# Bucket one-hots of a segment sum in single-column comparisons shared by two engines, and other generation sizes, in a four-layer graph network kernel

## The chip, the cores and the metric

The kernel runs on one core of a Trainium2 chip. The metric is the device time of one execution in microseconds (us). An execution drives TensorE (PE, matmuls; PEld is its weight load), VectorE (DVE), ScalarE (ACT), GpSimd (POOL) and SyncE (SP, which only issues transfers). DMAs are issued by SP, ACT and POOL.

## The reference

A graph with 6250 nodes (64 features) and 200,000 edges passes through four layers, each a layer norm, a relu and a graph operation whose result is added to x. The last one is what is changed here:

```python
seg = edge_index[0]                                   # src of each edge
sums = segment_sum(edge_attr, seg, num_segments=n)    # edge_attr: 200000 x 48
cnt = segment_sum(ones, seg, num_segments=n)
v_e = sums / maximum(cnt, 1.0)[:, None]
comb = concatenate([x, v_e, u[batch]], axis=1)
h = relu(comb @ W1 + b1); h = relu(h @ W2 + b2)
return h @ W3 + b3
```

## The kernel before

**Sorting the edges.** The edges are cut into 49 blocks of 4096 (the last has 3392). Each edge row becomes three bf16 parts of its 48 attributes, a one and a key (the node's place within its bucket of 128 nodes, 1 to 128). GpSimd scatters these rows into 49 buckets in DRAM (`l3_sorted`), 128 rows per indirect DMA, 32 DMAs per block (L737; 27 for the last). Two blocks are scattered early (L719), the other 47 from the middle of the execution on, beside the message passing of the second and third layer, so that the scatter of block 46 to 48 falls into the sum described next.

**Splitting a block** is done ahead of its scatter by ACT and DVE in three steps (`split_high`, `split_middle`, `split_low`, L863 to L892; DVE's part is `split_less`, L1296). There are three row buffers, so `split_high(m)` waits until block m-3 of the 47 has been scattered (L869). The steps are dealt out by hand over the phases of the kernel (`PHASES`, `step_at`); 25 of them lie in the first generation of the sum, about one per two buckets, behind the bucket's own work on ACT and on DVE. The last `split_high` (m = 46) stands behind bucket 42 and waits for the 46th block of the 49.

**The sum.** Each bucket has room for three generations of rows: the first takes what the first `GEN_END[0]` = 36 blocks bring, the second what comes up to block 44, the third the rest. So a generation can be summed as soon as its blocks are scattered. The room is 26, 7 and 4 chunks of 128 rows (`CAPC`). The sum runs over the 3 x 49 buckets n in order. For each bucket:

- SP loads its rows into one of three buffers (`sorted_in`, L615), as soon as the sum of bucket n-3 is done (L613); ahead of each generation it waits for the scatters of its blocks (L609).
- A one-hot matrix of 128 x 128 per chunk (`node_hot`, two buffers) is made from the keys. First generation: DVE copies the keys to f32 (L1720), compares 17 columns one by one with a row of 1 to 128 (L1723, `tensor_scalar`, f16 to bf16); ACT makes the other 9 as relu(1 - |key - row|), one Abs per column (L1007) and one Relu over all (L1009). Second and third generation: DVE alone, one `tensor_tensor` over all columns with both operands broadcast (L1726).
- PE sums the bucket with one matmul per chunk into one of three banks (L2117); it waits for the load, the one-hots and, in the first generation, for ACT's part (L2109 to L2114).
- DVE takes the sum of bucket n-1 out (`node_out`, L1735 to L1740) behind the one-hots of bucket n, and waits for PE there.

In the third generation, every four buckets form a batch of the three dense layers (`mlp_turn`, `mlp_first`, `mlp_second`, `mlp_third`, one after each bucket's sum on PE; relus on ACT, L991 and L997; copies and the result on DVE, L1700 and L1706). There are 12 batches and a short last one.

Of the kernel before, what the change touches and what calls it, by code (L numbers as in the profile page):

```python
# [11 lines left out]
P = 128  # L12
# [31 lines left out]
SB_K = 32  # L44
SB = P * SB_K
NSB = E // SB
GEN_END = (36, 44, NSB + 1)
REST_K = (E - NSB * SB) // P
REST_TAIL = E - NSB * SB - REST_K * P
REST_DMAS = REST_K + 1  # L50
NBK = SRC_T
GENS = 3
CAPC = (26, 7, 4)
CAP = [c * P for c in CAPC]
ROWS_ALL = NBK * sum(CAP)
FRONT = 8192
ONE, KEY = 3 * D48, 3 * D48 + 1
WL = 3 * D48 + 2
ACT_HOTS = 9
PHASES = ((26, 16), (26, 18), (26, 16), (13, 8), (26, 13), (26, 16), (13, 8), (26, 15), (49, 25), (49, 0))  # L60
AGG_PHASE, DENSE_PHASE, SUM_PHASE = (0, 1, 2, 4, 5, 7), (3, 6), (8, 9)
BLK = 8
# [54 lines left out]
def build(nc, A, out):  # L117
    f32, f16, bf16, i32, i16, f8 = mybir.dt.float32, mybir.dt.float16, mybir.dt.bfloat16, mybir.dt.int32, mybir.dt.int16, mybir.dt.float8e4
    ALU, ACT, AX = mybir.AluOpType, mybir.ActivationFunctionType, mybir.AxisListType
    ctx = ExitStack()  # L120
    with ctx:
# [163 lines left out]
        io256 = sb("io256", [P, 2 * P], f16)  # L285
# [56 lines left out]
        def s(name):  # L342
            if name not in S:
                S[name] = sem(name)
            return S[name]
# [406 lines left out]
        def _(act):  # L752
# [61 lines left out]
            for pair in range(PAIRS):  # L814
                t = 2 * pair
# [78 lines left out]
            def split_step(phase, slot, parts):  # L894

                blk, part = divmod(step_at.get((phase, slot), -1), 3)
                if (phase, slot) in step_at and part in parts:
                    if part == 0:
                        split_middle(blk + 2)
                    elif part == 1:  # L900
                        split_low(blk + 2)
                    elif blk + 2 < NSB - EARLY:
                        split_high(blk + 3)
# [93 lines left out]
                act.activation(mlp_h2[:, 0:n], bank[5][:, 0:n], ACT.Relu, bias=m_b2[:]).then_inc(s("dense_relu"), 1)  # L997

            with act.If(flag2):
                for t in range(NBK):  # L1000
                    first = CAPC[0] - ACT_HOTS
                    hots = node_hot[t % 2][:, first:CAPC[0], :]
                    act.wait_ge(s("node_key"), t + 1)
                    act.wait_ge(s("node_mm"), t + 1)
                    act.sem_inc(s("turn"), 1)
                    for k in range(ACT_HOTS):
                        ins = act.activation(hots[:, k, :], io256[:, 0:P], ACT.Abs, bias=node_keys[t % 2][:, first + k:first + k + 1], scale=-1.0)  # L1007
                    ch.link(ins)
                    act.activation(hots, hots, ACT.Relu, bias=ones[:, 0:1], scale=-1.0).then_inc(s("act_hot"), 1)  # L1009
                    split_step(SUM_PHASE[0], t, (0, 1, 2))  # L1010
                for n in range(NBK, (GENS - 1) * NBK):
                    split_step(SUM_PHASE[n // NBK], n % NBK, (0, 1, 2))
                act.wait_ge(s("node_hot"), (GENS - 1) * NBK + 1)
                for t in range(NBK):
                    if t % BT == 3 and t > BT:
                        mlp_relu1(t // BT - 1)
                    if t % BT == 0 and t >= 2 * BT:
                        mlp_relu2(t // BT - 2)
                    if t % BT == 1:
                        mlp_h(t // BT)  # L1020
                mlp_h(NB - 1)
                mlp_relu1(NB - 2)
                mlp_relu2(NB - 2)
                mlp_relu1(NB - 1)
                mlp_relu2(NB - 1)
# [9 lines left out]
        def _(v):  # L1035
# [673 lines left out]
            with v.If(flag2):  # L1709
                chains.append(fast)  # L1710

                def node_hots(gen, n):

                    slot, q, keys = n % 3, n % 2, sorted_in[n % 3][:, 0:CAPC[gen], KEY:WL]
                    v.wait_ge(s(f"sorted_in{slot}"), n // 3 * 16 + 16)
                    v.wait_ge(s("node_mm"), n + 1)
                    if gen == 0:
                        if n >= 2:
                            v.wait_ge(s("act_hot"), n - 1)
                        v.tensor_copy(node_keys[q][:], keys.rearrange("p k a -> p (k a)")).then_inc(s("node_key"), 1)  # L1720
                        v.wait_ge(s("node_key"), n + 1)
                        for k in range(CAPC[0] - ACT_HOTS):
                            ins = v.tensor_scalar(node_hot[q][:, k, :], io256[:, 0:P], node_keys[q][:, k:k + 1], None, ALU.is_equal)  # L1723
                        ins.then_inc(s("node_hot"), 1)
                    else:
                        v.tensor_tensor(node_hot[q][:, 0:CAPC[gen], :], io256[:, 0:P].unsqueeze(1).to_broadcast([P, CAPC[gen], P]),  # L1726
                                        keys.to_broadcast([P, CAPC[gen], P]), ALU.is_equal).then_inc(s("node_hot"), 1)

                def node_out(gen, n):

                    t, slot = n - gen * NBK, n % 3
                    v.wait_ge(s("node_mm"), n + 3)
                    parts = bank[slot][:, 0:3 * D48].rearrange("p (m d) -> p d m", m=3)
                    if gen == 0:
                        v.tensor_reduce(U[:, t, 0:D48], parts, axis=AX.X, op=ALU.add)  # L1735
                        v.tensor_copy(cnt[:, t:t + 1], bank[slot][:, ONE:KEY]).then_inc(s("node_read"), 1)
                    else:
                        link(v.tensor_reduce(later_sum[n % 2], parts, axis=AX.X, op=ALU.add))
                        v.tensor_tensor(U[:, t, 0:D48], U[:, t, 0:D48], later_sum[n % 2], ALU.add)
                        v.tensor_scalar(cnt[:, t:t + 1], bank[slot][:, ONE:KEY], cnt[:, t:t + 1], 1.0 if gen == GENS - 1 else 0.0, ALU.add, ALU.max).then_inc(s("node_read"), 1)  # L1740

                for n in range((GENS - 1) * NBK):
                    node_hots(n // NBK, n)
                    if n:
                        node_out((n - 1) // NBK, n - 1)
                    if n % NBK == 0 and n:
                        v.wait_ge(s("node_read"), n)
                    split_step(SUM_PHASE[n // NBK], n % NBK)
                for t in range(NBK):
                    n = (GENS - 1) * NBK + t  # L1750
                    node_hots(GENS - 1, n)
                    node_out((n - 1) // NBK, n - 1)
                    if t == 0:
                        v.wait_ge(s("node_read"), n)
                    if t % BT == 0 and t:
                        v.wait_ge(s("node_read"), n)
                        mlp_edges(t // BT - 1, U)
                    if t % BT == 1 and t > BT:
                        mlp_turned(t // BT - 1)
                    if t % BT == 0 and t > BT:  # L1760
                        mlp_result(t // BT - 2)
                node_out(GENS - 1, GENS * NBK - 1)
                v.wait_ge(s("node_read"), GENS * NBK)
                mlp_edges(NB - 1, U)
                mlp_turned(NB - 2)
                mlp_turned(NB - 1)
                mlp_result(NB - 2)
                mlp_result(NB - 1)
                chains.pop()
# [12 lines left out]
        def _(pe):  # L1782
# [323 lines left out]
            with pe.If(flag2):  # L2106
                def node_sums(gen, n):

                    pe.wait_ge(s(f"sorted_in{n % 3}"), n // 3 * 16 + 16)  # L2109
                    pe.wait_ge(s("node_hot"), n + 1)  # L2110
                    if gen == 0:
                        pe.wait_ge(s("act_hot"), n + 1)
                    if n >= 3:
                        pe.wait_ge(s("node_read"), n - 2)  # L2114
                    pe.sem_inc(s("turn"), 1)
                    for k in range(CAPC[gen]):
                        ins = pe.matmul(bank[n % 3][:, 0:KEY], node_hot[n % 2][:, k, :], sorted_in[n % 3][:, k, 0:KEY],  # L2117
                                        start=k == 0, stop=k == CAPC[gen] - 1)
                    ins.then_inc(s("node_mm"), 1)

                for n in range((GENS - 1) * NBK):
                    node_sums(n // NBK, n)
                for t in range(NBK):
                    node_sums(GENS - 1, (GENS - 1) * NBK + t)
                    b = t // BT - 1
                    if b >= 0:
                        (mlp_turn, mlp_first, mlp_second, mlp_third)[t % BT](b)
                mlp_first(NB - 2)
                mlp_turn(NB - 1)
                mlp_second(NB - 2)  # L2130
                mlp_third(NB - 2)
                mlp_first(NB - 1)
                mlp_second(NB - 1)
                mlp_third(NB - 1)
# [29 lines left out]
```

## Time and profile before

| | |
|---|---|
| time, median of 3 runs | 4293.2 us (4284.37 to 4298.82) |
| the profiled execution's own time | 4296.52 us |
| span of its profile | 4294.8 us |
| mean granted TensorE clock | 0.827 of full speed |
| busy: PE, DVE, ACT, POOL | 67%, 65%, 35%, 72% of the span |

Times in the rows below are counted from the start of the span. Busy time is the union of an engine's instructions; a row of the timeline may merge several instructions (x9). "issue" is waiting that the profile shows no cause of.

### The profile page before, as it was taken

What the parts mean: (1) busy time and instruction counts of PE and PEld (TensorE: products, weight loads), DVE (VectorE), ACT (ScalarE), POOL (GpSimd) and SP (SyncE); (2) the same over time, 40 slices, a digit from 0 to 9 for tenths busy, and PEclk for the clock granted to TensorE, in tenths of its full rate; (3) what the DMA queues carried; (4) which work ended last, traced back from release to release, by engine and by line L of the source; (5) the groups of instructions that cost most, each with busy time, mean ns of one, the idle gap of its engine ahead of it and who ended that gap; (6) DMA issues with size and microseconds to landing.
All of it is one profiled execution on the core that took longest, in us unless ns stands there. A gap on an engine that the chain in (4) does not pass through costs nothing.

```text
span 4294.8 us, 78563 instructions
## 1 busy us (share of the span) xinstructions
PE 2870.4 (67%) x18300; PEld 1679.0 (39%) x18301; DVE 2770.4 (65%) x9841; ACT 1514.7 (35%) x3742; POOL 3077.9 (72%) x3186
## 2 busy tenths in 40 slices
PE   6477777777777777777717694485768559434457
PEld 2244444444444444444403342242334334234334
DVE  6799898998998989889853311513332232476586
ACT  4244444444444444344421221132122222178701
POOL 2577777777777777777777777777777777777760
PEclk9799899998999999889858896795888759767756
DMA  8544444444444444444327694491677518556452
GB/s 255 181 103 108 112 102 106 108 107 105 108 105 108 102 107 112 101 105 108 79 72 276 239 328 163 152 331 51 221 262 277 206 51 298 181 174 214 163 144 71
DMA packets 675892, 665.50 MB, mean 155 GB/s; under 512 B 527973, under 2 KB 549843, under 8 KB 675763
## 3 DMA queue, kind: packets, MB, share of 16 engines
q1 hardware_dynamic: 358419, 476.35, 33.9%
q0 software_dynamic: 100064, 110.65, 12.0%
q10 hardware_dynamic: 217280, 77.10, 7.1%
q8 instruction: 42, 0.69, 0.1%
q14 instruction: 87, 0.71, 0.1%
HBM read 465.01 MB, written 195.49 MB: 154 GB/s over the span
## 4 chain that ended last, share of the span: by engine, by line
POOL 34%; issue 11%; PE 2%; DVE 2%; ACT 1%; DMA 0%; POOLq 0%; DVEq 0%; ACTq 0%; SPq 0%
POOL l_sorted L737 32%; POOL l_sorted L719 1%; PE bank L1998 1%; PE bank L2095 1%; PE bank L2089 0%; PE bank L2103 0%; DVE hid_T L1726 0%; ACT arena L997 0%; ACT arena L991 0%; POOL ld_all L711 0%; DVE arena L1700 0%; ACT bank L860 0%; PE bank L2055 0%; ACT arena L861 0%; DVE work L1316 0%
## 5 line engine op out<-in xcount | busy, mean ns | idle before, releaser
L711 POOL DMA_INDIRECT ld_all<-rel_table,rel_and_z x1564 | 1493.3, 955 | 504.1 <-issue 406.6
L737 POOL DMA_INDIRECT l_sorted<-arena,l_pos x1499 | 1487.7, 992 | 461.3 <-issue 456.3
L1910 PE MATMUL bank<-hid_T 128*128 128x400 f16 x2346 | 847.4, 361 | 504.4 <-DVE arena L1431 436.0
L1911 PE MATMUL bank<-hid_T 128*128 128x384 f16 x2346 | 830.4, 354 | 0.0
L1422 DVE TENSOR_SCALAR hid_T<-count_key,hid_T 128x400 f16<-128x400 int16 x2346 | 634.8, 337 | 18.5 <-PE bank L1915 12.0
L804 ACT CAST ld_all<-bank 128x400 fp8e4<-128x400 f32 x391 | 192.4, 492 | 1123.0 <-DMA adjacency<-ld_all 860.7
L1910 PEld LDWEIGHTS bank<-hid_T 128*128 x2346 | 239.1, 102 | 741.0 <-issue 585.5
L1998 PE MATMUL bank<-ld_all 128*128 128x512 fp8e4 (+1 forms) x1950 | 427.4, 378 | 76.1 <-DVEq L1334 73.8
L1915 PE MATMUL bank<-ld_all,arena 128*32 x4692 | 430.3, 234 | 0.1
L1998 PE MATMUL bank<-rel_and_z,ld_all 128*128 128x512 fp8e4 (+1 forms) x1872 | 394.3, 367 | 1.6 <-DMA rel_and_z<-adjacency 1.5
L1915 PEld LDWEIGHTS bank<-ld_all,arena 128*32 128x32 f32 x4692 | 321.2, 113 | 173.0 <-issue 128.4
L1349 DVE COPY accT<-bank 128x512 f32<-128x512 f32 (+1 forms) x78 | 51.2, 656 | 487.1 <-PE bank L1998 482.1
L1396 DVE TENSOR_SCALAR hid_T<-io,arena 128x256 f16<-128x256 f16 x1564 | 357.6, 303 | 0.1
L1998 PEld LDWEIGHTS bank<-ld_all 128*128 128x128 f16 x1950 | 189.2, 102 | 288.4 <-issue 101.2
L1911 PEld LDWEIGHTS bank<-hid_T 128*128 x2346 | 240.6, 103 | 131.7 <-issue 48.0
L2117 PE MATMUL bank<-ld_all,hid_T 128*128 128x145 bf16 x1217 | 141.3, 292 | 207.0 <-issue 83.2
L1998 PEld LDWEIGHTS bank<-rel_and_z,ld_all 128*128 128x128 f16 x1872 | 177.4, 98 | 206.3 <-issue 2.5
L807 ACT ACTIVATE ld_all<-bank,minus_max 128x400 f16<-128x400 f32 x391 | 238.2, 609 | 0.0
L808 ACT ACTIVATE ld_all<-bank,minus_max 128x384 f16<-128x384 f32 x391 | 231.2, 591 | 0.0
L919 ACT COPY G<-bank 128x256 f32<-128x256 f32 (+1 forms) x78 | 27.8, 358 | 543.8 <-PE bank L2008 541.3
L2117 PEld LDWEIGHTS bank<-ld_all,hid_T 128*128 128x128 bf16 x1217 | 121.2, 129 | 239.2 <-issue 239.0
L805 ACT CAST ld_all<-bank 128x384 fp8e4<-128x384 f32 x391 | 189.7, 485 | 0.0
(314 smaller groups left out, 4260.1 us busy)
## 6 DMA issues: line engine op xcount, KB each, us to landing
ld_all<-adjacency SPq DMA_DIRECT2D x144, 832.0 KB, 6.3
rel_and_z<-adjacency SPq DMA_DIRECT2D x144, 832.0 KB
l_sorted<-zeros SPq DMA_DIRECT2D x156, 424.0 KB
arena<-in_edge_attr SPq DMA_DIRECT2D x195, 256.0 KB
adjacency<-ld_all ACTq DMA_DIRECT2D x391, 104.0 KB
ld_all<-l_sorted SPq DMA_DIRECT2D x33, 949.0 KB, 5.8
ld_all<-rel_table,rel_and_z POOLq DMA_INDIRECT x1564
l_sorted<-arena,l_pos POOLq DMA_INDIRECT x1517
```

The lines of the kernel that those rows point to most:

```text
L711: pool.indirect_dma_start(ring[:, c % RING, 0:TW], None, rel_table, bass.IndirectOffsetOnAxis(ap=rel_i[:, c:c + 1], axis=0)).then_inc(s(f" ...
L737: pool.indirect_dma_start(l3_sorted, bass.IndirectOffsetOnAxis(ap=l3_pos[0:parts, n * SB_K + k:n * SB_K + k + 1], axis=0), rows16[q][0:par ...
L804: act.copy(count_stage[:, 0:w0], b0[:, 0:w0], saturate=False)
L807: act.activation(over_junk[:, 0:w0], b0[:, 0:w0], ACT.Relu, bias=minus_max[:], accum_out=over[:, bass.ds(g * 2, 1)])
L808: act.activation(over_junk[:, w0:GW], b1[:, 0:GW - w0], ACT.Relu, bias=minus_max[:], accum_out=over[:, bass.ds(g * 2 + 1, 1)]).then_inc(s( ...
L1396: v.tensor_scalar(lo_ring[:, q * K + k, :], io256[:], lo_in[:, k0 + k:k0 + k + 1], None, ALU.is_equal)
L1422: v.tensor_scalar(pair_hot[q % 2][:, k, :], count_key[:], pair_in[q % 2][:, k:k + 1], None, ALU.is_equal)
L1910: pe.matmul(b0[:, 0:w0], low[:, 0:P], pair_hot[q % 2][:, k, 0:w0], start=k == 0, stop=k == CG - 1)
L1911: pe.matmul(b1[:, 0:GW - w0], low[:, P:2 * P], pair_hot[q % 2][:, k, 0:GW - w0], start=k == 0, stop=k == CG - 1)
L1915: ins = pe.matmul(half_sums[q // 4][:, q % 4 * TW:(q % 4 + 1) * TW], weights[q % 2][:, k, :], ring[:, bass.ds((first64 + k) % RING, 1), 1: ...
L1998: ins = pe.matmul(bank[slot][:, 0:n * GN].rearrange("p (g d) -> p g d", d=GN), x16[:, 2 * u + side, :], a_piece[i][:, 0:n, (u - u0) * GN:( ...
L2117: ins = pe.matmul(bank[n % 3][:, 0:KEY], node_hot[n % 2][:, k, :], sorted_in[n % 3][:, k, 0:KEY], start=k == 0, stop=k == CAPC[gen] - 1)
```

## The change

The generations are cut at blocks 36 and 46 (before: 36 and 44), with room for 26, 8 and 3 chunks (before: 26, 7 and 4; the total stays at 37). In the first generation ACT makes 7 columns instead of 9, and DVE 19 instead of 17. The second generation is made as the first: DVE copies the keys and compares 5 columns one by one, ACT makes 3 with three Abs and one Relu, and PE waits for both. The third generation keeps the wide comparison, over 3 columns. The split steps stay behind the same buckets.

```diff
-GEN_END = (36, 44, NSB + 1)
+GEN_END = (36, 46, NSB + 1)
-CAPC = (26, 7, 4)
+CAPC = (26, 8, 3)
-ACT_HOTS = 9
+ACT_HOTS = (7, 3, 0)
...
-                for t in range(NBK):
-                    first = CAPC[0] - ACT_HOTS
-                    hots = node_hot[t % 2][:, first:CAPC[0], :]
-                    act.wait_ge(s("node_key"), t + 1)
-                    act.wait_ge(s("node_mm"), t + 1)
+                for n in range((GENS - 1) * NBK):
+                    gen = n // NBK
+                    first = CAPC[gen] - ACT_HOTS[gen]
+                    hots = node_hot[n % 2][:, first:CAPC[gen], :]
+                    act.wait_ge(s("node_key"), n + 1)
+                    act.wait_ge(s("node_mm"), n + 1)
                     act.sem_inc(s("turn"), 1)
-                    for k in range(ACT_HOTS):
-                        ins = act.activation(hots[:, k, :], io256[:, 0:P], ACT.Abs, bias=node_keys[t % 2][:, first + k:first + k + 1], scale=-1.0)
+                    for k in range(ACT_HOTS[gen]):
+                        ins = act.activation(hots[:, k, :], io256[:, 0:P], ACT.Abs, bias=node_keys[n % 2][:, first + k:first + k + 1], scale=-1.0)
                     ch.link(ins)
                     act.activation(hots, hots, ACT.Relu, bias=ones[:, 0:1], scale=-1.0).then_inc(s("act_hot"), 1)
-                    split_step(SUM_PHASE[0], t, (0, 1, 2))
-                for n in range(NBK, (GENS - 1) * NBK):
-                    split_step(SUM_PHASE[n // NBK], n % NBK, (0, 1, 2))
+                    split_step(SUM_PHASE[gen], n % NBK, (0, 1, 2))
...
-                    if gen == 0:
+                    if gen < GENS - 1:
                         if n >= 2:
                             v.wait_ge(s("act_hot"), n - 1)
-                        v.tensor_copy(node_keys[q][:], keys.rearrange("p k a -> p (k a)")).then_inc(s("node_key"), 1)
+                        v.tensor_copy(node_keys[q][:, 0:CAPC[gen]], keys.rearrange("p k a -> p (k a)")).then_inc(s("node_key"), 1)
                         v.wait_ge(s("node_key"), n + 1)
-                        for k in range(CAPC[0] - ACT_HOTS):
+                        for k in range(CAPC[gen] - ACT_HOTS[gen]):
                             ins = v.tensor_scalar(node_hot[q][:, k, :], io256[:, 0:P], node_keys[q][:, k:k + 1], None, ALU.is_equal)
                         ins.then_inc(s("node_hot"), 1)
                     else:
...
                     pe.wait_ge(s("node_hot"), n + 1)
-                    if gen == 0:
+                    if gen < GENS - 1:
                         pe.wait_ge(s("act_hot"), n + 1)
```

## Rows read from the trace of the kernel before

**Rows 1.** The page's chain that ended last, shares of the span by engine.
```profile
POOL 34%; issue 11%; PE 2%; DVE 2%; ACT 1%; DMA 0%; POOLq 0%; DVEq 0%; ACTq 0%; SPq 0%
```

**Rows 2.** POOL's timeline: start, duration, engine, line, operation, count; idle before, releaser.
```profile
4078.29 1.42 POOL L737 DMA_INDIRECT l_sorted<-arena,l_pos  x1 [0.30 <-issue]
...
4161.61 0.97 POOL L737 DMA_INDIRECT l_sorted<-arena,l_pos  x1 [0.31 <-issue]
...
4170.53 0.90 POOL L737 DMA_INDIRECT l_sorted<-arena,l_pos  x1 [0.30 <-issue]
```

**Rows 3.** Timeline of PE in the sums: one bucket, the second generation, the third.
```profile
4047.13 3.32 PE L2117 MATMUL bank<-ld_all,hid_T 128*128 128x145 bf16 x26 [12.62 <-issue]
...
4078.97 0.62 PE L2117 MATMUL bank<-rel_and_z,hid_T 128*128 128x145 bf16 x7 [1.18 <-issue]
...
4160.57 1.01 PE L2117 MATMUL bank<-ld_all,hid_T 128*128 128x145 bf16 x7 [0.58 <-issue]
4175.60 0.65 PE L2117 MATMUL bank<-rel_and_z,hid_T 128*128 128x145 bf16 x4 [14.02 <-DVE hid_T L1726]
```

**Rows 4.** Busy us (and instructions) by stretch: PE, PEld, DVE, ACT, POOL; clock, DMA, GB/s.
```profile
3850.00:3900.00 50.00, 23.64 (x234) 21.83 (x233) 34.44 (x181) 43.78 (x98) 38.11 (x40) 0.75 0.64 218
...
4100.00:4150.00 50.00, 29.14 (x203) 21.42 (x201) 46.30 (x115) 0.00 (x0) 41.16 (x30) 0.50 0.65 174
```

**Rows 5.** Timeline of the second generation, PE, DVE and POOL.
```profile
4093.66 1.08 DVE L1726 TENSOR_TENSOR hid_T<-io,rel_and_z 128x896 bf16<-128x896 f16 x1
...
4094.30 1.28 POOL L737 DMA_INDIRECT l_sorted<-arena,l_pos  x1 [0.30 <-issue]
...
4094.84 1.01 PE L2117 MATMUL bank<-rel_and_z,hid_T 128*128 128x145 bf16 x7 [0.58 <-issue]
...
4095.25 1.08 DVE L1726 TENSOR_TENSOR hid_T<-io,ld_all 128x896 bf16<-128x896 f16 x1
...
4095.89 1.28 POOL L737 DMA_INDIRECT l_sorted<-arena,l_pos  x1 [0.30 <-issue]
```

**Rows 6.** Timeline of ACT late in the first generation.
```profile
4039.74 0.33 ACT L873 CAST arena<-l_key 128x32 bf16<-128x32 f16 x1 [7.30 <-DMA l_sorted<-arena,l_pos]
...
4045.66 1.25 ACT L1009 ACTIVATE hid_T<-hid_T,ones 128x1152 bf16<-128x1152 bf16 x1
...
4052.68 1.63 ACT L860 CAST bank<-dst_f 128x512 f32<-128x512 bf16 x3 [1.85 <-DVE dst_f L1300]
```

**Rows 7.** Timeline of the first bucket of the first generation.
```profile
3774.07 0.18 DVE L1720 CAST node_key<-ld_all 128x26 f32<-128x26 bf16 x1 [0.30 <-DVE x L1618]
3774.29 2.93 DVE L1723 TENSOR_SCALAR hid_T<-io,node_key 128x128 bf16<-128x128 f16 x17
3774.40 2.74 ACT L1007 ACTIVATE hid_T<-io,node_key 128x128 bf16<-128x128 f16 x9 [12.97 <-DVE node_key L1720]
```

**Rows 8.** Groups by line and shape, 3774 to 4294: busy us, mean ns of one.
```profile
L1726 DVE TENSOR_TENSOR hid_T<-io,ld_all 128x512 bf16<-128x512 f16 x32 | 21.8, 681 | 0.0
...
L1007 ACT ACTIVATE hid_T<-io,node_key 128x128 bf16<-128x128 f16 x441 | 133.6, 386 | 16.5 <-DVE node_key L1720 13.0 <-ACT arena L884 2.4 <-issue 1.2
```

**Rows 9.** DMA issues, second and third generation: KB each, median us to landing.
```profile
ld_all<-l_sorted SPq DMA_DIRECT2D x31, 255.5 KB, 2.9
...
ld_all<-l_sorted SPq DMA_DIRECT2D x32, 146.0 KB, 2.2
```

**Rows 10.** Timeline of PE: first dense layer of batches, third generation.
```profile
4183.65 2.08 PE L2089 MATMUL bank<-arena,m_w 112*128 112x512 f32 x2 [0.30 <-DVE arena L1700]
...
4192.77 1.12 PE L2089 MATMUL bank<-arena,m_w 112*128 112x512 f32 x2 [0.72 <-DVE arena L1700]
...
4199.98 1.13 PE L2089 MATMUL bank<-arena,m_w 112*128 112x512 f32 x2 [0.72 <-DVE arena L1700]
...
4270.95 2.07 PE L2089 MATMUL bank<-arena,m_w 112*128 112x512 f32 x2 [0.48 <-DVE arena L1700]
...
4280.92 2.07 PE L2089 MATMUL bank<-arena,m_w 112*128 112x512 f32 x2 [0.96 <-DVE arena L1700]
```

## The prediction

> **What bounds the kernel now.** I read the chain that ended last first. Most of its entries are GpSimd's scatters, with the 0.30 us between two of them as "issue" [rows 1]: GpSimd issues without a pause until its last DMA ends at 4170.53 + 0.90 = 4171.4 [rows 2]. The third generation waits for that: its first matmul starts at 4175.60, after 14.02 us in which PE had nothing [rows 3]. From there the tail runs to the end of the span, 119 us.
>
> The second view is the busy time by stretch. In the first generation GpSimd gets 40 DMAs into 50 us beside 181 instructions of DVE; in the second only 30, and the clock stands at 0.50 [rows 4]. The timeline shows why: a DMA that starts while DVE's wide comparison runs ends 0.84 us after that comparison (4093.66 + 1.08 = 4094.74, and 4094.30 + 1.28 = 4095.58; the next pair does the same), so GpSimd gets one DMA per bucket, at DVE's pace of 1.59 to 1.9 us [rows 5]. From 4078.29 to 4161.61 I count 51 DMAs, 1.634 us each; a free one is 0.97 + 0.30 = 1.27 [rows 2].
>
> The third view is ACT, which seems to bound the first generation, busy 43.8 of 50 us [rows 4]. But late in it ACT stands still for 7.30 us before the last `split_high`, until GpSimd's scatter of the 46th block has landed, at 4039.74 [rows 6]. So the end of the first generation hangs on GpSimd too: it is 4039.74 plus the six buckets behind that step.
>
> **First generation.** ACT loses two Abs and 256 of 1152 Relu columns. An Abs is 2.74/9 = 0.30 us [rows 7]. Between 128 columns at 0.386 [rows 8] and 1152 at 1.25 [rows 6] a column costs 0.84 ns, so 256 are 0.22. That is 0.82 us per bucket, 40 us over 49 buckets. Nearly all of it goes into a longer wait at the `split_high` steps, since GpSimd's 32 DMAs per block (41 us) don't change and six buckets already fit into them. What counts is the stretch behind 4039.74. There ACT waits for DVE's split after every second bucket (1.85 us before L860 [rows 6], once more before the next step), DVE for PE's sum, and PE for ACT. So of six buckets three stand on this path, and the end moves by 3 x 0.82 = 2.5 us. DVE's two more comparisons (2.93/17 = 0.17 each [rows 7]) run beside ACT's part, and are late for nobody while DVE's part stays the shorter. Were all six on the path, it would be 4.9 us; were DVE's part the longer, nothing.
>
> **GpSimd in the second generation.** The wide comparison goes. If the narrow ones leave GpSimd alone, as in the first generation [rows 4], the 51 DMAs take 51 x 1.27 and GpSimd ends 51 x (1.634 - 1.27) = 18 us earlier, at 4153, and the third generation could start 4.2 us behind that (4175.60 - 4171.4), at 4157.2. The later cut (46 blocks) costs no wait: that block has landed by 4039.74, before the second generation begins. The two blocks less behind the cut move no scatter.
>
> **The second generation's own pace** then decides. Before, 47 buckets go from 4078.97 to 4160.57 [rows 3], 1.736 us each, and that isn't DVE's 1.59 [rows 5]. With three buffers, a load can only be issued when the bucket three before is summed, so three buckets can't be quicker than one load + its comparison + its sum: 3 x 1.736 = 5.21 = 1.08 (comparison) + 0.10 (to PE) + 1.01 (seven matmuls) [rows 5] + 3.02. The rest agrees with the load's 2.9 us to landing [rows 9] and its hand-over, so this ring is what sets the pace now.
>
> After the change the ring is, from a landed load on: key copy until ACT starts 0.33 (3774.07 to 3774.40) and three Abs 0.91 [rows 7]; Relu over 384 columns 0.63 with its gap, by the line through the two shapes above; to PE 0.22 (4045.66 + 1.25 to 4047.13) [rows 3, 6]; eight matmuls 1.13, from seven at 1.01 and four at 0.65 [rows 3, 5]; together 3.22 against 2.19 before. The load grows from 255.5 to 292 KB; by 2.2 us at 146 KB and 2.9 at 255.5 [rows 9] that is 0.23 more, 3.25. Sum 6.47, or 2.16 us per bucket: what lay in one DVE instruction is now key copy, ACT's two steps and a second hand-over in series. DVE's own work (0.22 + 5 x 0.17 + 0.51 = 1.6) hides in it. The lower bound is the ring of two one-hot buffers, 3.22 + 0.51 for DVE's `node_out` = 3.73 per two buckets, 1.87 each, if loads cost nothing extra. The upper one is a load 0.7 us slower, 2.4 each. I take 2.16, since the load visibly limits now.
>
> **The sum.** The first sum of the second generation, at 4078.97 - 1.74 = 4077.2 before, comes at 4074.7. 48 x 2.16 = 103.7 later, at 4178.4, the last one starts, and 1.2 behind it the third generation, at 4179.6: 4.0 us later than now, and long after GpSimd's end at 4153. GpSimd's 18 us become waiting. In the tail the comparison shrinks from 681 ns [rows 8] by a quarter of its columns; at (1.08 - 0.68)/384 = 1.06 ns a column that is 0.14. It stands on the path in each of the first four buckets, and once per batch, ahead of the copy that the first dense layer waits for: 16 x 0.14 = 2.2 us gained (0 to 6.7, were it all 49). The fourth matmul saved lies under ACT's relus, I count it at nothing (5.9 at most, 49 x 0.12). Net +4.0 - 2.2 = +1.8 us on 4296.5. The median of the runs is 3.3 below that execution, so 4293.2 + 1.8 = **4295 us**.
>
> **Rivals.** *The second generation keeps up with GpSimd (faster).* At 1.69 us per bucket or less it ends before GpSimd, and the third generation starts at 4157.2: 18.4 earlier, with the tail 20.6, 4273 us. For it: the pace before was 1.74, and at the full clock eight matmuls would be 0.57, the ring of two 1.58. Against it: the load's ring would still be 5.9/3 = 1.97, and the clock is 0.50 there [rows 4]. Halfway, each 0.1 us of pace is 4.8 us; at 1.87 the sum is 4281.
>
> *TensorE stays at the low clock in the tail (slower).* From the first batch at 4183.65 to the last at 4280.92 there are 11 intervals [rows 10]; at the high level (first layer 1.12 us) one takes 7.21, at the low one (2.07) 9.97. They add up to 97.3; all low would be 109.7, 12.4 us more, 4307. It decides against me if at least ten of them are low, as sums of three matmuls instead of four give PE less to do. Against it: before, the clock rose in the tail though PE had just stood idle for 14 us. All high would be 79.3, 18 us less, 4277.
>
> *The narrow comparisons hold GpSimd as well (the change doesn't do what it says).* Then it gets one DMA per bucket again, but at 2.16 us: of 62 DMAs left at 4074.7, 49 take 106 us, the other 13 at 1.27 16 us, so GpSimd ends at 4197 and the third generation starts 25.6 later than now: 4293.2 + 25.6 - 2.2 = 4317. Against it stand 40 DMAs in 50 us beside 17 narrow comparisons per bucket [rows 4]. The Trainium skill (SBUF — State Buffer, section SBUF: two separate sides) says that a VectorE instruction in a two-port mode, or with two SBUF inputs, takes a port pair that GpSimd shares and keeps it to its end; the wide comparison agrees with that in the trace. Were the narrow ones in such a mode, the rule would give this rival's time; the first generation's scatters show no such holding.
>
> **How the numbers follow.** The forecast (pace 1.95 to 2.35, tail about as now) gets 0.53, with a range of its own from 4283 to 4305. GpSimd bounding again gets 0.17; a pace between 1.69 and 1.95 gets 0.08, half of it a gain of over 0.3%; the tail all low 0.12, all high 0.05; GpSimd held 0.05. 0.3% is 13 us, about what a measurement of this kernel can tell from no change. Faster by more: 0.17 + 0.04 + 0.05 = 0.26. Slower by more: 0.12 + 0.05 = 0.17. The same: 0.57. The range from 4274 to 4308 leaves out the held GpSimd and the outer halves of the fast and the low-clock case.
>
> **What would show it.** In the profile after: GpSimd's last scatter near 4153, its DMAs 0.97 us throughout; the last `split_high` still at about 4040, with some 10 us of waiting before it; buckets of the second generation 2.1 to 2.2 us apart, DVE's key copy waiting for a load; no gap on PE ahead of the third generation, which begins near 4180. I am wrong if the second generation's buckets come closer than 1.7 us, if the third one waits for GpSimd, if the first generation ends more than 5 us earlier, or if the batches of the tail have another length than now.

## The result, and the profile after

The changed kernel takes 4302.69 us (median of 20 runs, 4295.94 to 4309.08), the kernel before 4293.31 beside it (20 runs, 4278.58 to 4306.25): ratio 1.0022, interval 1.0013 to 1.0032, or 9.4 us more. In a second series it was 4308.93 (12 runs) beside 4296.56 (35 runs), ratio 1.0033 [1.0019, 1.0047]. The direction of the forecast's +1.8 us is right and the time lies in its range of 4274 to 4308, but the size of the loss is not the forecast one. The profiled execution took 4302.93 us, with a span of 4301.1.

The shares of the chain that ended last, by engine and then by line, from the page of the changed kernel:

```profile
POOL 26%; issue 11%; DVE 6%; PE 5%; DMA 2%; ACT 1%; POOLq 0%; DVEq 0%; ACTq 0%
POOL l_sorted L737 24%; PE bank L2116 3%; DVE hid_T L1722 2%; POOL l_sorted L719 1%; DMA ld_all<-l_sorted 1%; DMA rel_and_z<-l_sorted 1%; PE bank L1997 1%; PE bank L2094 1%; PE bank L2088 1%; PE bank L2102 0%; DVE dst_first L1299 0%; DVE dst_f L1299 0%; DVE src_f L1299 0%; ACT bank L860 0%; ACT arena L861 0%
```

GpSimd was 34% of this chain [rows 1]. The 8% that it lost went to PE, DVE and the bucket loads, and the comparisons (L1722) and the loads have entries of their own.

The timelines of the changed kernel, GpSimd in the second generation and at its end, then PE at both ends of the second generation and at the start of the third:

```profile
4099.73 0.97 POOL L737 DMA_INDIRECT l_sorted<-arena,l_pos  x1 [0.30 <-issue]
...
4149.45 0.90 POOL L737 DMA_INDIRECT l_sorted<-arena,l_pos  x1 [0.30 <-issue]
```

```profile
4074.21 0.68 PE L2116 MATMUL bank<-ld_all,hid_T 128*128 128x145 bf16 x8 [0.47 <-issue]
...
4179.47 1.13 PE L2116 MATMUL bank<-ld_all,hid_T 128*128 128x145 bf16 x8 [1.06 <-issue]
4180.40 0.57 PE L2116 MATMUL bank<-rel_and_z,hid_T 128*128 128x145 bf16 x3
...
4184.07 0.52 PE L2116 MATMUL bank<-ld_all,hid_T 128*128 128x145 bf16 x3 [1.54 <-DVE hid_T L1725]
```

A scatter takes 0.97 us beside the narrow comparisons, where it took 1.28 to 1.42 beside the wide one [rows 2, 5], and GpSimd ends at 4150.35 instead of 4171.4. It no longer matters: PE is in the second generation until 4180.6, and PE's 14 us gap [rows 3] is gone because the buckets fill it. They come (4179.47 - 4074.21)/48 = 2.193 us apart, and the third generation starts 4.8 us later than in the profile before.

What the engines waited for there, DVE's groups from 4074 to 4181 (last column: idle time just before, and what ended most of it):

```profile
L1722 DVE TENSOR_SCALAR hid_T<-io,node_key 128x128 bf16<-128x128 f16 x240 | 44.7, 261 | 1.7
L1737 DVE TENSOR_REDUCE hid_T<-bank 128x48 f32<-128x144 f32 x49 | 14.9, 304 | 7.3 <-PE bank L2116 6.6
...
L1719 DVE CAST node_key<-ld_all 128x8 f32<-128x8 bf16 x32 | 5.9, 184 | 10.7 <-DMA ld_all<-l_sorted 10.1
L1719 DVE CAST node_key<-rel_and_z 128x8 f32<-128x8 bf16 x16 | 2.9, 183 | 3.2 <-DMA rel_and_z<-l_sorted 2.5 <-DVE cnt L1735 0.5
```

The key copies wait 12.6 us for loads, but taking the sums out (L1737) waits 6.6 us for PE as well. So two loops seem to bind in turn, and these rows don't say which one is worth removing; the experiments below do.

Late in the first generation, ACT's rows with their waits, which answer to [rows 6]:

```profile
4039.38 0.33 ACT L873 CAST arena<-l_key 128x32 bf16<-128x32 f16 x1 [8.90 <-DMA l_sorted<-arena,l_pos]
4051.52 1.63 ACT L860 CAST bank<-dst_f 128x512 f32<-128x512 bf16 x3 [2.65 <-DVE dst_f L1299]
```

The last `split_high` starts where it did (4039.74 before), with a longer wait ahead of it. From 3778 to 4075, ACT waits 36.2 us for scatters at its `split_high` steps (L873), 13.5 before, and 41.5 us for DVE's parts of the splits, 29.2 before: 35 us of the 40 that its lighter work was forecast to turn into waiting, a third of them at DVE and not at GpSimd.

### The profile page after: what moved, and what is told of

Its sections match the earlier page's. It is cut to its first block, busy times and chain, and to the rows that moved or that the text cites. A ratio compares the mean times of both kernels' runs of the same rounds, so it can differ in the third digit from the quotient of the medians.

```text
span 4301.1 us, 79054 instructions
## 1 busy us (share of the span) xinstructions
PE 2866.3 (67%) x18300; PEld 1681.5 (39%) x18301; DVE 2780.2 (65%) x10184; ACT 1554.6 (36%) x3840; POOL 3054.8 (71%) x3186
## 4 chain that ended last, share of the span: by engine, by line
POOL 26%; issue 11%; DVE 6%; PE 5%; DMA 2%; ACT 1%; POOLq 0%; DVEq 0%; ACTq 0%
POOL l_sorted L737 24%; PE bank L2116 3%; DVE hid_T L1722 2%; POOL l_sorted L719 1%; DMA ld_all<-l_sorted 1%; DMA rel_and_z<-l_sorted 1%; PE bank L1997 1%; PE bank L2094 1%; PE bank L2088 1%; PE bank L2102 0%; DVE dst_first L1299 0%; DVE dst_f L1299 0%; DVE src_f L1299 0%; ACT bank L860 0%; ACT arena L861 0%
## 5 line engine op out<-in xcount | busy, mean ns | idle before, releaser
L737 POOL DMA_INDIRECT l_sorted<-arena,l_pos x1499 | 1466.8, 979 | 461.1 <-issue 456.2
L1722 DVE TENSOR_SCALAR hid_T<-io,node_key 128x128 bf16<-128x128 f16 x1176 | 205.6, 280 | 3.5
```

The lines of the kernel that those rows point to most:

```text
L737: pool.indirect_dma_start(l3_sorted, bass.IndirectOffsetOnAxis(ap=l3_pos[0:parts, n * SB_K + k:n * SB_K + k + 1], axis=0), rows16[q][0:par ...
```

## The experiments

Seven other kernels were run five rounds each beside the kernel before, and each of the two kernels of the case was looked at again. "Stretch" is the time from the first sum of the first generation to the first sum of the third, "tail" the rest of the span, both from the one profile of each kernel. In the last column, a batch is low where its first dense layer takes 2.07 us or more, against 1.12 at TensorE's higher clock level.

| kernel | ratio to before [interval] | us per bucket, second generation | stretch, us | tail, us | low batches of 12 |
|---|---|---|---|---|---|
| changed | 1.0022 [1.0013, 1.0032], 1.0033 [1.0019, 1.0047] | 2.19, 2.22 | 403.0, 404.3 | 120.7, 116.7 | 8, 7 |
| six load buffers | 0.9998 [0.9986, 1.0011] | 2.02 | 395.0 | 118.8 | 8 |
| four one-hot buffers | 1.0030 [1.0016, 1.0043] | 2.24 | 406.0 | 113.6 | 6 |
| both | 0.9967 [0.9954, 0.9979] | 1.65 | 377.6 | 128.4 | 12 |
| new sizes, wide comparison | 1.0029 [1.0015, 1.0042] | 1.94, then a gap | 406.9 | 115.2 | 6 |
| both buffers, wide comparison | 1.0023 [1.0011, 1.0034] | 1.74, then a gap | 398.1 | 128.5 | 12 |
| sharing, old sizes | 1.0004 [0.9989, 1.0019] | 2.11 | 397.2 | 125.3 | 9 |
| before, 7 columns on ACT | 1.0007 [0.9993, 1.0021] | 1.81, then a gap (1.74, 1.85, 1.81 before) | 393.8 | 122.0 | 8 |

My theory was that the ring of three load buffers sets the second generation. The rival was the ring of two one-hot buffers with its hand-overs, and that GpSimd's freedom brings nothing.

**Six load buffers.** In the second and third generation each 26-chunk buffer serves as two, so that a load can go out six buckets ahead.

```diff
-                            sp.wait_ge(s("node_mm"), n)
+                            sp.wait_ge(s("node_mm"), n if n < NBK + 3 else n - 3)
...
+            sub, turn = (n - NBK) // 3 % 2, (n - NBK) // 6
...
+            return sorted_in[n % 3][:, sub * CAPC[1]:(sub + 1) * CAPC[1], :], name, (past + turn + 1) * 16
```

> The changed kernel with six load buffers instead of three in the second and third generation (each of the three is cut in two); nothing else moves. My theory: the ring of three loads paces the second generation at 2.19 us per bucket; with six buffers the ring of two one-hot buffers is left (key copy to ACT 0.3, ACT 1.6, to PE 0.2, matmuls 1.13, node_out and back 0.55: 3.8 per two buckets), so 1.9 us per bucket, 48 x 0.29 = 14 us less, 4289 us. Rival: the two one-hot buffers (or the clock of the matmuls) already set the 2.19; then loads wait no more but the pace stays, 4303 us.

Measured: 4297.76 us beside 4297.94 of the kernel before, so about 10 to 15 us better than the changed kernel. The load does limit, but the pace falls only to (4174.07 - 4077.07)/48 = 2.02 us. DVE's groups from 4078 to 4180 show that its waiting has moved from the loads (12.6 us in the changed kernel) to PE (6.6 there):

```profile
L1747 DVE TENSOR_REDUCE hid_T<-bank 128x48 f32<-128x144 f32 x53 | 16.2, 306 | 13.1 <-PE bank L2127 13.0
...
L1729 DVE CAST node_key<-ld_all 128x8 f32<-128x8 bf16 x32 | 5.8, 182 | 1.6 <-DMA ld_all<-l_sorted 1.5
L1729 DVE CAST node_key<-rel_and_z 128x8 f32<-128x8 bf16 x15 | 2.6, 174 | 0.0
```

The timeline of this kernel shows what is next, one turn of the one-hot loop:

```profile
4110.41 0.15 DVE L1729 CAST node_key<-ld_all 128x8 f32<-128x8 bf16 x1
...
4110.72 0.98 ACT L1017 ACTIVATE hid_T<-io,node_key 128x128 bf16<-128x128 f16 x3
...
4111.74 0.61 ACT L1019 ACTIVATE hid_T<-hid_T,ones 128x384 bf16<-128x384 bf16 x1
...
4112.03 0.31 DVE L1747 TENSOR_REDUCE hid_T<-bank 128x48 f32<-128x144 f32 x1 [0.52 <-PE bank L2127]
...
4112.56 1.13 PE L2127 MATMUL bank<-ld_all,hid_T 128*128 128x145 bf16 x8 [0.57 <-issue]
...
4113.73 0.31 DVE L1747 TENSOR_REDUCE hid_T<-bank 128x48 f32<-128x144 f32 x1
...
4114.32 0.16 DVE L1729 CAST node_key<-rel_and_z 128x8 f32<-128x8 bf16 x1
```

Key copy to ACT 0.31, three Abs to the Relu 1.02, Relu 0.61, to PE 0.21, eight matmuls 1.13, to the reduction 0.04, and 0.59 until the key copy two buckets on: 3.91 us per two buckets, 1.96 each. No row of it waits for a load. The prediction had put this ring at 3.73.

**Four one-hot buffers,** with three load buffers: the one-hots and keys of the second generation alternate within each buffer, and DVE takes a sum out two buckets late instead of one.

```diff
+            sub = (n - NBK) // 2 % 2 if n >= NBK else 0
...
-                    act.wait_ge(s("node_mm"), n + 1)
+                    act.wait_ge(s("node_mm"), n + 1 - more)
...
+                    if n > NBK + 1:
+                        node_out((n - 2) // NBK, n - 2)
```

> The changed kernel with four one-hot and key buffers instead of two in the second and third generation, and DVE taking out the sum of bucket n-2 instead of n-1 behind the one-hots of bucket n in the second; three load buffers as before. My theory: the load ring stays, 2.1 to 2.19 us per bucket, 0 to 4 us less, 4299 to 4303 us. Rival (the one-hot buffers set the pace): DVE's own 1.65 us per bucket, the second generation ends about with GpSimd, 25 us less, 4278 us.

Measured: 4310.40 us, 1.0030 of before, the same as the changed kernel. This rival falls as the sole cause: with the one-hot loop opened the pace stays at 2.24. So the load's ring by itself takes as long as the 2.22 of the changed kernel, and what DVE waits there for PE it would otherwise wait for loads. In this kernel DVE's key copies wait 15.7 and 9.1 us for the loads (4078 to 4180), and its reductions for nothing:

```profile
L1745 DVE TENSOR_REDUCE hid_T<-bank 128x48 f32<-128x144 f32 x45 | 13.4, 299 | 0.0
...
L1727 DVE CAST node_key<-ld_all 128x8 f32<-128x8 bf16 x31 | 5.9, 189 | 15.8 <-DMA ld_all<-l_sorted 15.7
L1727 DVE CAST node_key<-rel_and_z 128x8 f32<-128x8 bf16 x15 | 2.8, 186 | 9.2 <-DMA rel_and_z<-l_sorted 9.1
```

**Both.** The two edits together.

> Six load buffers and four one-hot buffers together. My theory: neither ring is left, DVE's own work of 1.65 us per bucket is; the second generation ends near 4155, GpSimd (last scatter at 4150, as in the changed kernel) is again as late, and the third generation starts at about 4156 instead of 4180.5: 25 us less than the changed kernel, 4278 us, 15 us below the kernel before. Rival (something else paces, the matmuls at the low clock or ACT): 1.9 us or more per bucket, 4289 us or more.

Measured: 4284.65 us beside 4297.94, ratio 0.9967: 0.55 to 0.66% below the changed kernel, and faster than both kernels of the case. Opening one ring gave 10 to 15 us, opening the other nothing, both together 24 to 28. Its busy time by stretch (PE, PEld, DVE, ACT, POOL; clock, DMA share, GB/s), and PE at the end of its second generation:

```profile
4100.00:4150.00 50.00, 35.21 (x249) 26.80 (x248) 47.79 (x282) 48.97 (x125) 38.11 (x40) 0.50 0.80 216
```

```profile
4155.12 1.13 PE L2139 MATMUL bank<-ld_all,hid_T 128*128 128x145 bf16 x8 [0.47 <-issue]
4156.99 0.52 PE L2139 MATMUL bank<-rel_and_z,hid_T 128*128 128x145 bf16 x3 [0.74 <-DVE hid_T L1743]
```

ACT is now busy 48.97 of 50 us: its three Abs and the Relu (0.98 + 0.61) are the new pace, 1.6 us. And GpSimd, which ends at 4152.14 + 0.94 = 4153.1, releases the third generation 3.9 us later, at 4156.99 (its first comparison waits 1.68 us for the load). PE's last sum of the second generation ends at 4156.25, so GpSimd costs less than 1 us there and the two are nearly level. That is the prediction's first rival, whose start was put at 4157.2.

**New sizes, wide comparison.** The changed kernel without the sharing in the second generation.

```diff
-ACT_HOTS = (7, 3, 0)
+ACT_HOTS = (7, 0, 0)
...
-                    if gen < GENS - 1:
+                    if gen == 0:
```

> The changed kernel with the second generation's one-hots made by DVE's single wide comparison again (8 columns), all sizes as changed. My theory: GpSimd is held again, one DMA per bucket of 1.9 us, and ends near 4181; the third generation waits for it and starts at about 4185, 5 us later than in the changed kernel: 4307 us. Rival (the wide comparison doesn't hold GpSimd, its DMAs only compete with the loads): GpSimd ends near 4150, the second generation at 4168, 12 us less: 4291 us.

Measured: 4310.04 us, 1.0029 of before, as long as the changed kernel within the intervals. The two differ in what they wait for. A turn of this kernel, and its PE at the third generation:

```profile
4120.69 1.23 DVE L1725 TENSOR_TENSOR hid_T<-io,rel_and_z 128x1024 bf16<-128x1024 f16 x1 [0.19 <-DMA rel_and_z<-l_sorted]
4121.06 1.70 POOL L737 DMA_INDIRECT l_sorted<-arena,l_pos  x1 [0.30 <-issue]
```

```profile
4183.65 0.52 PE L2116 MATMUL bank<-rel_and_z,hid_T 128*128 128x145 bf16 x3 [16.22 <-DVE hid_T L1725]
```

The scatter again ends 0.84 us behind the comparison (4121.92 and 4122.76), GpSimd ends at 4179.7, and PE stands still for 16.22 us, until 4183.65, 3.9 us behind that end (my theory had 4181 and 4185). The Trainium skill (SBUF — State Buffer, section Who interferes with whom) says that a VectorE instruction with two inputs in SBUF contends with a GpSimd instruction that reads SBUF. The wide comparison's rows agree with it (1.70 us for a scatter that takes 0.97 otherwise). The same section counts `tensor_scalar` among the operations that can take the shared port pair where their operands meet the conditions. The runs here show no sign of it: 40 scatters in 50 us beside 282 instructions of DVE, in the kernel with both rings opened. Whether the narrow comparisons stay out of that pair, or hold it too briefly to be seen, no run separates.

**Both buffers, wide comparison.** The kernel with both rings opened, and the same edit as above.

> The new sizes with six load buffers and four one-hot buffers, but the second generation compared by DVE alone in one wide instruction. My theory: a wide comparison lets GpSimd have one scatter per instruction; with the loads early enough DVE makes a bucket in about 1.75 us (1.22 comparison and 0.51 for taking the sum out), so GpSimd's 58 to 62 scatters of that stretch end near 4175 to 4180 and the third generation waits for them, starting 4179 to 4184, with a gap of 10 us or more on PE ahead of it; 5 to 12 us slower than before, 20 to 27 slower than the same buffers with shared comparisons. Rival: the buffers alone carry the gain, GpSimd's freedom nothing: the third generation starts at about 4162, 10 us faster than before.

Measured: 4303.69 us beside 4296.56, ratio 1.0023. Its PE at the third generation:

```profile
4175.61 0.53 PE L2139 MATMUL bank<-rel_and_z,hid_T 128*128 128x145 bf16 x3 [17.50 <-DVE hid_T L1743]
```

GpSimd ends at 4171.67, earlier than I expected (4175 to 4180): from 4074 on, 47 scatters go one per bucket at 1.74 us and 13 free ones at 1.27, 98 us together. The gap of 17.5 us ahead of the third generation and the time bear out the theory: against the kernel before, the buffers gain nothing without GpSimd's freedom, and GpSimd's freedom gains nothing without the buffers. In the stretch the buffers do bring 8.8 us here (406.9 to 398.1), but in these two profiles the tail takes them, with 12 low batches against 6.

**Sharing, old sizes.** The change without its new sizes.

```diff
-GEN_END = (36, 46, NSB + 1)
+GEN_END = (36, 44, NSB + 1)
...
-CAPC = (26, 8, 3)
+CAPC = (26, 7, 4)
```

> The sharing alone, with the sizes of before (generations cut at blocks 36 and 44, 26, 7 and 4 chunks). My theory (the ring of three load buffers sets the second generation): one matmul less (0.12 us) and a load of 255.5 instead of 292 KB (0.23 us less) make 6.12/3 = 2.04 us per bucket, 2.07 if the ratio of measured to forecast pace of the changed kernel (2.19 to 2.16) holds; 48 of these are 98 to 99 us, so that the third generation starts 99 to 101 us behind the first sum of the second, at about 4175, where it starts before, 5 us ahead of the changed kernel; GpSimd ends near 4153. The tail is that of before. Time within 3 us of the kernel before. Rival: the two hand-overs to ACT alone set the pace, whatever the load and the chunks: 2.19 again, the third generation at 4180, 4 to 5 us slower than before.

Measured: 4300.96 us, 1.0004 of before. The interval holds both expectations, so the profile has to decide:

```profile
4072.03 0.61 PE L2116 MATMUL bank<-ld_all,hid_T 128*128 128x145 bf16 x7 [0.26 <-issue]
...
4173.24 1.01 PE L2116 MATMUL bank<-ld_all,hid_T 128*128 128x145 bf16 x7 [0.92 <-issue]
4174.04 0.69 PE L2116 MATMUL bank<-rel_and_z,hid_T 128*128 128x145 bf16 x4
```

2.11 us per bucket lies between the theory's 2.07 and the rival's 2.19. One chunk and 36.5 KB less are worth 0.11 us per bucket against the mean of 2.22 of the changed kernel's four profiles; by the ring it is (0.12 + 0.23)/3 = 0.12. In the same series the changed kernel is at 1.0033 [1.0019, 1.0047], with a stretch of 404.3 us against 397.2. So the sharing alone costs nothing that the times show, and most of the loss seems to come with the new sizes.

**Before, 7 columns on ACT,** and nothing else.

```diff
-ACT_HOTS = 9
+ACT_HOTS = 7
```

> The kernel before with 7 instead of 9 of ACT's columns in the first generation and nothing else. My theory: the first generation ends 2.5 us earlier (first sum of the second one near 4074.7 to 4076), but GpSimd is then held by the wide comparisons that much earlier, and is let go that much earlier, so its end stays near 4171 and the third generation starts at 4175 to 4176 as before: 0 to -1 us. Rival: ACT bounds the first generation and its 0.82 us per bucket are won: first sum of the second generation 10 us or more earlier, time 5 us or more below before. A second rival: DVE's two more comparisons are late for PE, the first generation ends later, 0 to +3 us.

Measured: 4297.81 us, ratio 1.0007 [0.9993, 1.0021]: no gain, the gain of 5 us or more is excluded. GpSimd ends at 4169.5, the third generation starts at 4173.68, and the stretch of 393.8 us lies within those of the kernel before, below. A loss of 0 to 3 us is not excluded by the time.

**The two kernels again.** The changed kernel five rounds more, then two profiles of each kernel, of a single execution each, unedited.

> The changed kernel again, beside the others on one chip. My theory: 6 to 13 us slower than before; third generation from 4178 to 4183; the tail behind it has the length that its batches at either clock give (9.84 us at the low, 7.08 at the high level), and the mean granted clock over the executions lies 0.002 to 0.004 below that of before, which at the about 1.06 us per 0.001 seen between executions of one kernel is 2 to 4 us: that is the part of the loss that the later start of the third generation does not explain. Rival: the clock is the same on the mean (within 0.001) and the difference to before is 5 us or less, so that the first comparison was off by its spread.

> The kernel before again, for a second profile. My theory: from the first generation's first sum to the third generation's first one 396 to 398 us (396.9 in the first profile), a tail of 119 us with 7 low batches, give or take 2.8 us for each batch more or less at the low clock. Rival: the tail of the first profile was a slow one, and 5 or fewer batches are low (113 us or less).

> The changed kernel again. My theory: 402 to 405 us from the first generation's first sum to the third's (402.95 and 404.3 so far), a tail that at the same number of low batches is 2.2 us shorter than that of before; what the times show beyond that is spread of the first 3700 us, which the change does not touch. Rival (TensorE at the low clock in the tail): the changed kernel's tail has two or more low batches more than that of before on the mean of these profiles, 5 us.

> The kernel before once more, with the expectations of its second profile.

> The changed kernel once more, with the expectations of its third profile.

| profile | first generation starts | GpSimd ends | third starts | stretch | tail | low batches | own time |
|---|---|---|---|---|---|---|---|
| before, first | 3778.67 | 4171.4 | 4175.60 | 396.9 | 119.2 | 7 | 4296.5 |
| before, second | 3796.58 | 4182.6 | 4186.80 | 390.2 | 121.9 | 8 | 4310.4 |
| before, third | 3782.43 | 4171.3 | 4175.54 | 393.1 | 105.0 | 1 | 4282.3 |
| changed, first | 3777.45 | 4150.4 | 4180.40 | 403.0 | 120.7 | 8 | 4302.9 |
| changed, again | 3789.62 | 4162.7 | 4193.88 | 404.3 | 116.7 | 7 | 4312.4 |
| changed, third | 3780.20 | 4153.6 | 4185.91 | 405.7 | 122.9 | 9 | 4310.6 |
| changed, fourth | 3780.05 | 4153.4 | 4184.71 | 404.7 | 130.3 | 12 | 4316.8 |

Three things come out. First, the stretch of the changed kernel is as expected (402 to 405 us, one profile 0.7 over), but my expectation for the kernel before was wrong: 390 and 393 us, not 396 to 398. The first profile, on which the prediction was built, had the longest of three. Second, in the kernel before, GpSimd's end sets the third generation, always 4.2 us behind it, and part of a late start is taken up on the way: 17.9 us of delay in the second profile became 11.2 at GpSimd's end and at the third generation, and PE's gap shrank from 14.02 to 5.46 us. In the changed kernel little is taken up: the second profile's first generation starts 12.2, 9.4 and 9.6 us behind that of the other three, its third generation 13.5, 8.0 and 9.2. Third, the tail swings with TensorE's clock, from 105.0 to 121.9 us before and from 116.7 to 130.3 in the changed kernel. First dense layers of the third profile of before and of the fourth of the changed kernel:

```profile
4192.70 1.12 PE L2089 MATMUL bank<-arena,m_w 112*128 112x512 f32 x2 [0.72 <-DVE arena L1700]
...
4261.27 1.13 PE L2089 MATMUL bank<-arena,m_w 112*128 112x512 f32 x2 [0.72 <-DVE arena L1700]
```

```profile
4193.93 2.07 PE L2088 MATMUL bank<-arena,m_w 112*128 112x512 f32 x2 [0.42 <-DVE arena L1699]
...
4291.51 2.08 PE L2088 MATMUL bank<-arena,m_w 112*128 112x512 f32 x2 [0.59 <-DVE arena L1699]
4301.36 2.08 PE L2088 MATMUL bank<-arena,m_w 112*128 112x512 f32 x2 [0.96 <-DVE arena L1699]
```

The rival of two or more additional low batches is met on the mean (9.0 in four profiles against 5.3 in three). But the counts run from 1 to 8 in the one kernel and from 7 to 12 in the other, and the three other kernels with a tail at three chunks and shared or wide comparisons at 1.94 to 2.24 us per bucket had 6, 6 and 8. The mean granted clock points the same way: 0.822 over the 12 executions of the second series against 0.827 over the 35 of before there, more than the 0.002 to 0.004 that I had expected, and 0.8235 over the 20 of the first series. But the kernel before with 7 columns on ACT is at 0.824 as well, and its time is that of before. That the changed kernel has a lower clock is measured; that the tail is where it costs time is not shown.

## Why the prediction was right or wrong, step by step

- **The first generation's end stays with GpSimd's 46th block: right; its 2.5 us: not confirmed.** The last `split_high` starts at 4039.38 after 8.90 us of waiting (forecast about 4040 and 10). In the first pair of profiles the second generation starts at 4074.21 instead of about 4077.2 (forecast 4074.7); but with starts of the first generation at 3780 to 3782 it is 4076.73 and 4077.73 in the changed kernel, and about 4077.6 before (4079.39 for its second sum). From the first sum of the first generation to that of the second it is 296.5 to 297.7 us after and about 295 to 298.5 before, so the gain, if there is one, lies within the spread between executions.
- **GpSimd is freed: right.** 0.97 us throughout, 40 scatters in 50 us, end at 4150 to 4154 where the first generation starts at 3777 to 3780 (forecast 4153). The rival of narrow comparisons that hold GpSimd falls. The forecast's count was off: from 4078.29 to 4161.61 the timeline of the kernel before has 49 scatters, 1.70 us each, and not 51 of 1.634. So 49 x (1.70 - 1.27) = 21 us are gained, and the end is 4150.4, where the first profile has it.
- **Its 18 us become waiting: right.** The third generation starts 30 to 32 us behind GpSimd's end in the changed kernel.
- **The ring of three load buffers at 2.16 us: the mechanism holds, the size is too small.** Four profiles give 2.19 to 2.26, 2.22 on the mean, which is 48 x 0.059 = 2.8 us. The ring was scaled from one profile's 1.736 us per bucket; the other two of the kernel before give 1.85 and 1.81, and with the mean of 1.80 the same sum comes to 2.22. That agreement was found afterwards, and no run tests it. The lower bound of 1.87 for the one-hot loop was too low as well: it is 1.96, not far below the load's ring, and opening that ring alone therefore gave 2.02 and not 1.87. To get below the kernel before, the two rings had to be opened together.
- **The third generation 4.0 us later: too small.** For executions whose first generation starts between 3777 and 3783 it is at 4175.5 and 4175.6 before, and at 4180.4, 4184.7 and 4185.9 after: 8 us later on the mean. Of the 4 us more than forecast, 2.8 are the pace; the rest fits the first generation's gain, which isn't there.
- **The tail 2.2 us shorter: right within the batches, wrong in the first four buckets and in "about as now".** Between two first layers of the same level it is 9.84 us instead of 9.98 at the low level and 7.08 instead of 7.21 at the high one, the 0.14 us forecast per batch: 1.5 us over 11 intervals. But the first dense layer comes 8.8 to 9.2 us behind the third generation's start, 8.0 before, where 0.56 us of gain were forecast for these four buckets. With PE's gap gone, a load is late there (the row below), and with six load buffers the distance is 7.88. So at the same clock the tail gains about 0.7 us and not 2.2. Tails with the same number of low batches (119.2 and 116.7 us at 7, 121.9 and 120.7 at 8) don't tell more, as they also differ in which batches are low. And that number was taken from one profile as fixed, which it is not: the counts go from 1 to 12, at 2.76 us for each batch.

```profile
4183.41 0.56 DVE L1725 TENSOR_TENSOR hid_T<-io,ld_all 128x384 bf16<-128x384 f16 x1 [0.91 <-DMA ld_all<-l_sorted]
```

- **The sum.** +8 for the third generation's start and -0.7 for the tail is +7, against 9.4 and 12.4 measured by the medians of the two series. The 2 to 5 us that are left are the size of one or two batches more at the low clock. This part stays open. The time is in the range because the range reaches 13 us to the slow side of the forecast; the terms on the path that missed (pace, first generation, tail) all missed to that side.
- **The rivals.** GpSimd as the bound again came true once both rings were opened, at the place foretold (4156.99 for 4157.2); its time did not: 13 us below the kernel before, not 20. In its profile all 12 batches are low, five more than in the profile that the forecast used, which is 13.8 us; whether it was so in the other executions is not shown. The tail all at the low clock occurred in one of four profiles of the changed kernel, and that execution took 4316.8 us, where 4307 was foretold.

## What to carry to other kernels

Freeing an engine from the critical path is worth only as much as the next ring allows: work out load, hand-overs, work and release around each set of buffers before splitting one instruction over two engines. Where two rings are nearly equally long, opening one shows little, so open both before judging the change. A ring's length read from one profile carries that profile's spread: 0.06 us per bucket were 2.8 us here. And where a stretch ends with a clock that changes between executions, one profile's tail is not a constant; take several before forecasting a few us.

## What the runs showed of the hardware that was not expected

Sixteen-bit single-column comparisons on DVE left GpSimd's indirect DMAs at 0.97 us even when DVE was busy 47.79 of 50 us, while one wide two-input comparison of 1.23 us made a scatter last 1.70. TensorE's granted clock in the same tail was the low level in 1 batch of 12 in one execution of the kernel before and in 8 of another. Both kernels with the busiest PE in the second generation (35.21 and 32.80 of 50 us at 0.50) then had all 12 batches low, but so did an execution of the changed kernel with 24.92 of 50, so PE's work ahead of the tail alone doesn't explain it.
